# A recommendation tower on one core: the first 128 examples gathered in two rounds of 64 rows, the second block's write to DRAM placed later

**Trace summary.** The page is one execution under the profiler, slowest core; times in us unless marked ns, Lnnn a source line. Parts: engine busy times, 40 slices in busy tenths (PEclk is TensorE's granted clock), DMA queues, the critical chain, the costliest instruction groups (busy, mean ns, idle before and its releaser), DMA issues.

```text
span 719.4 us, 6498 instructions
## 1 busy us (share of the span) xinstructions
PE 665.9 (93%) x1939; PEld 354.1 (49%) x1939; DVE 604.6 (84%) x374; ACT 202.8 (28%) x224; POOL 226.5 (31%) x143
## 2 busy tenths in 40 slices
PE   3436888999999999999999999999999999999997
PEld 3312343554545554555445454555455545554454
DVE  9754656999899998998899889999899889987480
ACT  0122122322234222531232224222342224223221
POOL 7577880006888700028788400000000000000000
PEclk9859898999999999999999999999999999999998
DMA  7669995897469944996399828984599349930000
GB/s 245 174 194 226 247 243 143 205 235 203 156 159 229 230 154 131 232 234 194 94 236 237 228 80 195 233 214 148 151 232 236 135 128 236 237 84 0 1 0 1
DMA packets 47699, 124.80 MB, mean 173 GB/s; under 512 B 11258, under 2 KB 18004, under 8 KB 47573
## 3 DMA queue, kind: packets, MB, share of 16 engines
q1 hardware_dynamic: 40359, 120.35, 66.4%
q0 software_dynamic: 4320, 1.11, 1.6%
q10 hardware_dynamic: 3004, 3.13, 1.4%
HBM read 122.01 MB, written 4.91 MB: 176 GB/s over the span
## 4 chain that ended last, share of the span: by engine, by line
PE 84%; DMA 6%; SPq 4%; POOL 3%; DVE 2%; issue 1%; ACT 0%; DVEq 0%
PE z L882 79%; DMA x0b<-x_dram 5%; SPq L422 3%; POOL emb L523 3%; PE spare L960 1%; DVE prod L813 1%; PE spare L864 1%; DMA emb<-in_tbl_dram,ids_sb 1%; PE spare L954 1%; PE spare L953 1%; DMA x_dram<-turned 0%; PE spare L956 0%; SPq L415 0%; DMA ids_sb<-in_ids_dram 0%; DVE w_low L740 0%
## 5 line engine op out<-in xcount | busy, mean ns | idle before, releaser
L882 PE MATMUL z<-prod,w_whole 128*128 128x512 f32 (+1 forms) x1056 | 475.3, 602 | 18.1 <-DVE prod L813 18.1
L813 DVE TENSOR_TENSOR prod<-x0rep,xk 128x2048 f32<-128x2048 f32 (+1 forms) x161 | 360.2, 2272 | 34.9 <-ACT xk L592 22.3
L882 PEld LDWEIGHTS z<-prod,w_whole 128*128 128x128 f32 (+1 forms) x1056 | 203.1, 193 | 249.8 <-issue 235.3
L523 POOL DMA_INDIRECT emb<-in_tbl_dram,ids_sb x135 | 225.5, 1670 | 178.3 <-PE spare L864 127.0
L628 ACT ACTIVATE high<-prod 128x2048 fp32r<-128x2048 f32 x48 | 91.7, 1910 | 218.0 <-DVE prod L813 137.7
L775 DVE TENSOR_TENSOR low<-prod,high 128x2048 fp32r<-128x2048 f32 x48 | 109.8, 2287 | 30.5 <-ACT high L628 30.5
L813 DVE TENSOR_TENSOR prod<-x0b,x0a 117x2048 f32<-117x2048 f32 (+1 forms) x33 | 64.7, 1963 | 19.5 <-DMA x0b<-x_dram 19.4
L882 PE MATMUL z<-high,w_high 128*128 128x512 f32 x192 | 76.6, 480 | 1.0 <-ACT high L628 1.0
L592 ACT ACTIVATE xk<-z,bias 64x512 f32<-64x512 f32 x64 | 43.7, 683 | 115.0 <-PE z L882 114.5
L882 PE MATMUL z<-low,w_high 128*128 128x512 f32 x192 | 54.0, 405 | 8.0 <-DVE low L775 8.0
L882 PE MATMUL z<-high,w_low 128*128 128x512 f32 x192 | 59.6, 391 | 0.0
(11 more groups left out here) (75 smaller groups left out, 158.6 us busy)
## 6 DMA issues: line engine op xcount, KB each, us to landing
x0rep<-x_dram SPq DMA_DIRECT2D x312, 256.0 KB, 9.2
x0b<-x_dram SPq DMA_DIRECT2D x56, 468.0 KB
x0a<-x_dram SPq DMA_DIRECT2D x8, 468.0 KB
x_dram<-turned SPq DMA_DIRECT2D x16, 156.0 KB
emb<-in_tbl_dram,ids_sb POOLq DMA_INDIRECT x135
w_cols<-in_L_rec_w_dram ACTq DMA_DIRECT2D x1, 760.5 KB
w_rows<-in_L_rec_w_dram ACTq DMA_DIRECT2D x1, 760.5 KB
x0rep<-in_tbl_dram SPq DMA_DIRECT2D x7, 78.1 KB
```

The lines of the kernel that those rows point to most:

```text
L523: pool.indirect_dma_start(emb[:, f, :], None, tables[f], bass.IndirectOffsetOnAxis(ap=column(f), axis=0)).then_inc(s_gather, 16)
L813: dve.tensor_tensor(dst, in0, in1, ALU.mult).then_inc(s_prod, 1)
L882: mm = pe.matmul(z[l][:, cols], weights, data[:, cols], start=start, stop=stop)
```

**Starting point.**

| what | us |
|---|---|
| median of three runs | 720.18 (716.84 to 723.1) |
| profiled execution, span | 719.4 |
| PE busy | 665.9 (93%) |
| DVE busy | 604.6 (84%) |
| POOL busy | 226.5 (31%) |
| ACT busy | 202.8 (28%) |
| DMA, mean over the span | 173 GB/s |
| chain that ended last, share of PE / DMA / SP's queue / POOL | 84% / 6% / 4% / 3% |

**Task.**

```python
e = jnp.stack([tbl_0[ids[:, 0]], ..., tbl_38[ids[:, 38]]], axis=1)     # (512, 39, 16)
x0 = xk = e
for idx, (W, b) in enumerate(params):                                 # 3 layers of 128 maps
    z = jnp.einsum('bhd,bkd,hks->bsd', x0, xk, W) + b[None, :, None]
    z = relu(z)
    if idx != n_layers - 1:
        xk = z[:, :64, :]
        direct.append(z[:, 64:, :])
    else:
        direct.append(z)
logit = jnp.sum(jnp.concatenate(direct, axis=1), axis=-1)
h = jnp.concatenate([logit, dense_ctx], axis=1)
h = relu(h @ W_top1 + b_top1); h = relu(h @ W_top2 + b_top2); y = h @ W_top3
```

**Patch.** The first 128 examples are gathered by 18 DMAs of 64 rows with a semaphore of its own for each round, then 18 more for the second 64 rows, whose numbers are loaded to partitions 0 to 63 in `ids_rest`. PE waits for the second round before the second block's transposes. The write of the second block to DRAM moves from just after `heads(0)` to just before the wait for it.

```diff
+        ids_rest = sb("ids_rest", [BB, F], I32)
...
             sp.dma_start(ids_sb[:], ids.rearrange("(t p) f -> p t f", p=P)).then_inc(s_ids, 16)
+            sp.dma_start(ids_rest[:], ids[BB:P, :]).then_inc(s_ids_rest, 16)
             load_tables(sp, 0)
...
             write_block(0, 0, 2)
             sp.wait_ge(s_dram, 2 * 16)
             heads(0)
-            write_block(0, 1, 4)
             rest_of_x0b(0, Run(prologue), 0)
...
             for g in GROUPS[1]:
                 if g == GROUPS[1][-1]:
                     sp.wait_ge(s_prod, run.products(run.find(0, 0)[-1]))
+                    write_block(0, 1, 4)
                     sp.wait_ge(s_dram, 4 * 16)
                     heads(1)
...
-            def gather(t, column):
+            def gather(f, rows, numbers, done):
+                pool.indirect_dma_start(emb[rows, f, :], None, tables[f],
+                                        bass.IndirectOffsetOnAxis(ap=numbers, axis=0)).then_inc(done, 16)
+
+            big = [f for f in range(F) if f not in small]
+            for f in big:
+                gather(f, slice(0, BB), ids_sb[0:BB, 0, f:f + 1], s_gather)
+            pool.wait_ge(s_ids_rest, 16)
+            for f in big:
+                gather(f, slice(BB, P), ids_rest[:, f:f + 1], s_gather_rest)
+            for t in range(1, BT):
+                pool.wait_ge(s_turned, t * D // 4)
                 for f in range(F):
-                    if t == 0 and f in small:
-                        continue
-                    pool.indirect_dma_start(
-                        emb[:, f, :], None, tables[f],
-                        bass.IndirectOffsetOnAxis(ap=column(f), axis=0)).then_inc(s_gather, 16)
-
-            for t in range(BT):
-                if t:
-                    pool.wait_ge(s_turned, t * D // 4)
-                gather(t, lambda f: ids_sb[:, t, f:f + 1])
+                    gather(f, slice(0, P), ids_sb[:, t, f:f + 1], s_gather)
...
             for i, dims, bank in first_turns():
                 rows = slice(i * BB, (i + 1) * BB)
+                if i:
+                    pe.wait_ge(s_gather_rest, 16 * (F - N_S))
                 for j, d in enumerate(range(D)[dims]):
```

More of the change, by code:

```diff
@@ L285, in cin_tower @@
         s_ids = sem("ids_loaded")
+        s_ids_rest = sem("ids_of_second_block_loaded")
         s_dense = sem("dense_loaded")
@@ L306, in cin_tower @@
         s_gather = sem("rows_gathered")
+        s_gather_rest = sem("rows_of_second_block_gathered")
         s_turned = sem("transposes_done")
```

**Estimate beforehand.** The prediction took the kernel around the change to be bound by a chain, later by DMA. It summed 720.2 - 3.5 + 4.5 = 721.2, leaned higher to 722.0 us for a cost that scales less, range 717.0 to 728.0.

**Effect.** Slower: a run takes 2.4% more time than it did.

| | before | after |
|---|---|---|
| median, us | 719.37 (716.84 to 723.1, 4 runs) | 736.35 (735.45 to 739.6, 4 runs) |
| span of the profiled execution, us | 719.4 | 737.8 |
| ratio to before, 95% interval | | 1.0235 [1.0199, 1.0270] |

What follows compares the result with a forecast made beforehand.

Steps and rivals of the forecast that it cites:

- no change: Whole kernel: likeliest outcome, 722.0 us, with a chance of 0.82 of staying within 1% of the time before.
- The first round will be shorter: POOL's first gathers: if 64 rows cost about 0.7 us, the round ends some 4 us earlier and the chain gains about 3.5.
- The second round lands near 47 us: Second gathers on POOL: the round ends near 44 us and its rows land near 47.
- PE's contractions start about as before: PE, layer 0: first contraction, at 48.77 us before, starts about as before or slightly later.
- the rest is absorbed: Layer 1: its waits for x0rep absorb a slightly later start of PE's contractions; no cost in the sum.
- The late write leaves the DMA queue empty for about 4.5 us: Second block's write behind the x0rep loads: 1.3 us of bytes plus 2 to 4 us latency, about 4.5 us lost.
- The way to slower: POOL's gather cost fixed: second round ends near 52 us, PE 8 us late, 728 us; slower by over 1% 0.13.

**Why the prediction was wrong.**

Forecast was no change, 722.0 us in a range of 717 to 728, and the kernel took 736.35 us, 1.0235 times the time before. The main cause of the loss is that ScalarE's program has the copies of the second block's transposes ahead of the high weights (the rounded copies of the raw weights): the second round of gathers held those copies, and with them the weights and the loads of the biases, until about 59 us, and the loads of `x0rep` could start only behind the weights, 12.6 us late. With only the weights and bias loads moved ahead of those copies, the ratio fell from 1.0235 to 1.0093, about 10 us of the 17. The late write cost 4.3 to 5.3 us, and about 2 us were left.

1. *The first round will be shorter, since part of a gather's cost goes with its rows, and gives 3.5 us.* Wrong. A gather of 64 rows took POOL 0.90 us against 0.94 for 128, with the same 0.30 us of issue; eighteen of them save 0.7 us, and PE's first transposes started at 34.23 us against 33.3 (32.84 to 33.85 in five more kernels with two rounds). The term was nothing that shows. The Trainium skill, page "DMA: Bandwidth & Descriptors", section "Anatomy of one DMA — SWDGE (gpsimd) path", says that descriptor generation is small and that the completion of a transfer makes up most of a fixed cost. The trace agrees that halving a gather saves little, but POOL itself is held 0.90 us by each, and now 36 times in place of 18.

2. *The second round lands near 47 us, PE's contractions start about as before, and the rest is absorbed.* The second round landed at 56.9 us and the contractions started at 59.54 in place of 48.77. That late contractions are absorbed was right, but for what part of the last 2 us may be theirs: with ScalarE's order changed they still began 9.9 us late, and VectorE then still waited 6.06 and 4.52 us for DMA; with the write taken from behind the loads too, the kernel took 1.0031 times the time before. **This is the step that failed all the same, since it followed the second round to PE alone.** The second block's transposes go on to ScalarE, whose copies wait for them, and everything behind the copies in that program waits too; this term stood at nothing in the sum. The chain was: copies done at 59.4, high weights from 59.34 instead of 37.10, low weights on VectorE (what the rounding left out) after a wait of 12.27 us, VectorE's third product of layer 0, and SyncE's first load of x0rep at 69.12 instead of 56.51. From there the prologue is bound by DMA, so such a delay goes through: with the write back in its old place and only the two rounds kept, the loads of `x0rep` began 9.6 us late, the product that needs the last of them came 9.6 us late, and the kernel took 1.0162 times the time before. The Trainium skill's page "TensorE: Matmul & The Clock Gate", section "Architectural detail: the array is 16× 32×32, not 1× 128×128", says that ScalarE and VectorE take their instructions in strict order. The trace agrees: ScalarE sat idle for 21.2 us ahead of the copies although the raw weights had been there since 37.4.

3. *The late write leaves the DMA queue empty for about 4.5 us, and nothing gives it back.* Right in mechanism and size. SyncE waited 21.22 us for 0.31 MB behind the loads of x0rep, the DMA engines fell to 95 and 47 GB/s in two windows of 2 us, and the write moved alone in the kernel before cost 1.0060, 4.3 us (the product behind the last loads came 5.8 us late, so a little may have been given back). Taking it out of the changed kernel gave 5 us back, and moving it ahead of the backlog with ScalarE's order mended gave 0.6%. The Trainium skill's page "DMA: Bandwidth & Descriptors", section "Queues, rings and completion order", says that each DMA engine takes the descriptors of a ring in order. The 21.22 us agree, as 0.31 MB alone take 1.4 us at 228 GB/s.

4. *The way to slower is a fixed cost of the gathers, 728 us.* The condition came true: the second round ended at 52.8 us, and PE's contractions began 10.8 us late. The price was too low by 8 us, because it was worked out from PE's delay in place of ScalarE's.

The sum by what the runs measured afterwards: 0 for the first round, +10 for ScalarE's order, +4.5 for the write, +2 for what is left, 16.5 of the 17 us. The cause of the last 2 us was not isolated.

**What to carry to other kernels.**

When a new wait is put into one engine's program, follow the awaited data to every engine that consumes it, and at each read what stands behind it in program order, work that has nothing to do with the data above all; here it was weight splitting and bias loads. A store whose completion will be waited for should be issued ahead of a large backlog on its queue, not behind it. Halving a gather pays only if its cost goes with its rows, which a single profile of one size cannot tell.

**What the runs showed of the hardware.**

In these kernels the time that an indirect gather held POOL hardly depended on its rows: 0.90 us for 64, 0.94 us for 128, both of 64 bytes a row. Single ones took longer with either size, 4.72 us in the kernel before (128 rows, at 51.66 us) and 4.72 us in a kernel with two rounds (64 rows, at 50.87 us).

Small loads were slow while the DMA engines were full, even though another engine had issued the load on them. With the weights alone moved ahead of the copies, ScalarE's loads of 0.5 KB went out between 60.3 and 65.8 us, beside SyncE's loads of x0rep, and took up to 22.5 us; in the kernel after, with the DMA engines nearly idle, the median of six of the nine was 2.1 us. First the kernel after, by its DMA issues from 40 to 135 us (the last figure is the median in us to landing), then the kernel with the weights moved, by the answer on the bias tile:

```profile
bias<-in_b_top_dram ACTq DMA_DIRECT2D x6, 0.5 KB, 2.1
```

```profile
DMA to landing us min/median/max: 8.8/15.2/22.5
```

With the bias loads moved ahead as well, they went out from 48.5 us on and the first evacuation went from 87.68 to 72.03 us.
